# Two attention layers in one kernel: order of the first projections, and of scores and values in some steps

**Profile.** The page is one execution under the profiler, slowest core; times in us unless marked ns, Lnnn a source line. Parts: engine busy times, 40 slices in busy tenths (PEclk is TensorE's granted clock), DMA queues, the critical chain, the costliest instruction groups (busy, mean ns, idle before and its releaser), DMA issues.

```text
span 687.6 us, 15948 instructions
## 1 busy us (share of the span) xinstructions
PE 648.0 (94%) x6428; PEld 187.0 (27%) x6428; DVE 647.2 (94%) x738; ACT 595.2 (87%) x1122; POOL 220.8 (32%) x268
## 2 busy tenths in 40 slices
PE   4689999999999999999999999999999999999993
PEld 2222222222222332322222333322222222222332
DVE  7699999999999988999999998999999999999586
ACT  4548999999999778799999888799999999999880
POOL 6475001111113169882112258894001311111100
PEclk9699999999999999999999999999999999999997
DMA  3605001001013001033002100033102101000020
GB/s 116 208 28 202 24 26 38 25 25 38 25 33 92 4 24 38 25 112 112 29 21 70 54 27 28 10 117 116 37 25 68 60 25 39 24 26 8 9 91 31
DMA packets 19666, 36.28 MB, mean 53 GB/s; under 512 B 6236, under 2 KB 6268, under 8 KB 19592
## 3 DMA queue, kind: packets, MB, share of 16 engines
q1 hardware_dynamic: 13432, 21.55, 9.9%
q0 software_dynamic: 6128, 13.67, 6.0%
q10 hardware_dynamic: 32, 0.03, 0.0%
HBM read 18.66 MB, written 16.11 MB: 51 GB/s over the span
## 4 chain that ended last, share of the span: by engine, by line
PE 78%; DVE 12%; ACT 5%; issue 2%; DMA 1%; POOL 1%; ACTq 0%; DVEq 0%; POOLq 0%
PE PV L546 36%; PE ST L531 32%; DVE NM L809 9%; ACT PT L688 4%; PE MX L494 3%; PE MX L607 1%; ACT E L702 1%; PE ST L593 1%; PE ST L512 1%; PE ST L599 1%; PE MX L630 1%; DVE stats L896 1%; PE MX L620 1%; DVE Z L1043 1%; DMA X<-x 1%
## 5 line engine op out<-in xcount | busy, mean ns | idle before, releaser
L809 DVE TENSOR_REDUCE NM<-MX 128x1 f32<-128x1024 f32 x512 | 584.6, 1212 | 15.7 <-PE MX L494 15.1
L688 ACT ACTIVATE PT<-ST 128x512 f32<-128x512 f32 x1024 | 554.9, 596 | 45.4 <-PE ST L531 30.8
L546 PE MATMUL PV<-PT,VA 128*32 128x256 f32 x4096 | 327.8, 392 | 6.1 <-ACT E L702 5.5
L494 PE MATMUL MX<-STK,STQ 62*128 62x512 bf16 x1024 | 310.3, 386 | 10.2 <-DMA STK<-KB 5.1
L531 PE MATMUL ST<-STQ,STK 64*128 64x512 bf16 x1024 | 309.3, 382 | 0.0
L546 PEld LDWEIGHTS PV<-PT,VA 128*32 128x32 f32 x4096 | 81.3, 108 | 213.7 <-issue 112.2
L531 PEld LDWEIGHTS ST<-STQ,STK 64*128 64x128 bf16 x1024 | 63.3, 93 | 201.5 <-ACT PT L688 173.1
L1063 POOL TENSOR_SCALAR NB<-TM 16x128 bf16<-16x128 f32 x31 | 9.0, 290 | 313.9 <-ACT TM L709 310.4
L494 PEld LDWEIGHTS MX<-STK,STQ 62*128 62x128 bf16 x1024 | 59.9, 94 | 26.5 <-DVE NM L809 18.5
L1135 POOL TENSOR_TENSOR RN<-N,half_neg 128x32 f32<-128x32 f32 x8 | 43.6, 5449 | 0.2
L350 POOL DMA_DIRECT2D STQ<-NB x62 | 34.4, 556 | 9.1 <-POOL NB L1065 9.1
(11 more groups left out here) (134 smaller groups left out, 272.8 us busy)
## 6 DMA issues: line engine op xcount, KB each, us to landing
STQ<-q_parts SPq DMA_DIRECT2D x62, 96.0 KB
STK<-k_parts SPq DMA_DIRECT2D x62, 96.0 KB
q_parts<-QB POOLq DMA_DIRECT2D x9, 256.0 KB, 2.9
q_parts<-QB POOLq DMA_DIRECT2D x3, 768.0 KB, 4.7
k_parts<-KB POOLq DMA_DIRECT2D x9, 256.0 KB, 2.9
k_parts<-KB POOLq DMA_DIRECT2D x3, 768.0 KB, 6.3
head_sums<-E SPq DMA_DIRECT2D x124, 18.0 KB
ON<-head_sums POOLq DMA_DIRECT2D x6, 256.0 KB, 3.6
```

What stands on the lines that cost most here:

```text
L494: done = nc.tensor.matmul(MX[:, use % 2, here], STQ[rows, pm % BUFS, qt * 128:(qt + 1) * 128], STK[rows, pm % BUFS, here], start=True, sto ...
L546: last = nc.tensor.matmul(PV[32 * g:32 * g + 32, cols], VA[:, p // PAIRS % 2, v:v + 32], PT[:, s % 2, j, cols], start=(s == 0 and part == ...
L688: nc.scalar.activation(PT[:, s % 2, j, :], st_bank(use), ACT.Exp).then_inc(st_taken, 1)
L809: nc.vector.tensor_reduce(NM[:, pm % 2, c:c + 1], MX[:, use % 2, :], AX.X, ALU.max, negate=True)\
```

**Starting point.**

- median of 3 runs: 689.51 us (688.51 to 690.47)
- the profiled execution: 689.49 us, span 687.6 us, granted TensorE clock 0.982
- TensorE busy: 648.0 us, 94%
- VectorE busy: 647.2 us, 94%
- ScalarE busy: 595.2 us, 87%
- GpSimd busy: 220.8 us, 32%
- chain that ended last: TensorE 78%, VectorE 12%, ScalarE 5%
- row maxima, L809: 512 x 1212 ns
- exponentials, L688: 1024 x 596 ns

**Reference program.**

```python
x = x + attn(layernorm(x))            # layer 1
x = x + gated_attn(layernorm(x))      # layer 2

def attn(x):
    q, k, v = heads(x @ Wq.T + bq), heads(x @ Wk.T + bk), heads(x @ Wv.T + bv)
    w = softmax(einsum('bhsd,bzhd->bhsz', q, k) / sqrt(8))
    return merge(einsum('bhsz,bzhd->bshd', w, v)) @ Wo.T + bo

def gated_attn(x):
    q, k, v = ...                     # as above, with weights of its own
    q = (q / norm(q) + query_embedding) * softplus(temperature)
    h = merge(softmax(q @ k.T / sqrt(8)) @ v)
    # gates from softmax(h @ Wr.T + br), its top 3 of 15, and softmax(h @ Ws.T + bs)
    return (h * gates.sum(-1)) @ Wp.T + bp
```

**Patch.** The first projections run in the order keys, keys, queries, queries, and the second query half gets a bank of its own. Keys are loaded into the first pair's tile by SyncE alone, queries by GpSimd in two halves, each with its own semaphore; the maxima of query rows 0 to 3 wait for the first half, those of rows 4 to 7 for the second too. The pieces of the second batch move from after rows 0 to 7 of the first pair's maxima to after rows 2 to 7 and after rows 0 and 1 of the next pair's, where two matmuls without use stood (`keep_clock`). ScalarE makes the second bf16 parts of the second batch ahead of its copies of the values. In the loop, a step that carries a piece or has no maxima runs three scores, both value blocks and then the fourth score, in place of two scores, a value block, two scores, a value block.

```diff
@@ -251,22 +251,23 @@
 
 
         first_bank = {("t", 0, 0): ST[:, 0, :], ("t", 0, 1): ST[:, 1, :],
-                      ("q", 0, 0): MX[:, 0, 0:HALF], ("k", 0, 0): MX[:, 1, 0:HALF],
-                      ("q", 0, 1): MX[:, 0, HALF:], ("k", 0, 1): MX[:, 1, HALF:],
+                      ("k", 0, 0): MX[:, 0, 0:HALF], ("k", 0, 1): MX[:, 1, 0:HALF],
+                      ("q", 0, 0): MX[:, 0, HALF:], ("q", 0, 1): ST[:, 0, :],
                       ("v", 0, 0): ST[:, 2, :], ("v", 0, 1): PV[:, :],
                       ("t", 1, 0): ST[:, 0, :], ("t", 1, 1): ST[:, 1, :],
                       ("q", 1, 0): PV[:, :], ("q", 1, 1): ST[:, 2, :],
                       ("k", 1, 0): ST[:, 0, :], ("k", 1, 1): ST[:, 1, :],
-                      ("v", 1, 0): PV[:, :], ("v", 1, 1): ST[:, 0, :]}
+                      ("v", 1, 0): PV[:, :], ("v", 1, 1): ST[:, 2, :]}
         FIRST = list(first_bank)
 
-        BETWEEN = {qt: FIRST[8 + qt:9 + qt] for qt in range(TILES)}
+        BETWEEN = {(0, qt): FIRST[6 + qt:7 + qt] for qt in range(2, TILES)}
+        BETWEEN[1, 0], BETWEEN[1, 1] = FIRST[14:15], FIRST[15:]
 
         x_loaded = [sem(f"x_loaded{b}") for b in range(B)]
         w_loaded = sem("w_loaded")
         ones_ready = sem("ones_ready")
         fill_ready = sem("fill_ready")
-        ld_queries = sem("ld_queries")
+        ld_queries = [sem(f"ld_queries{half}") for half in range(2)]
         ld_first, ld_first_shift = sem("ld_first"), sem("ld_first_shift")
         scaled = sem("scaled")
         small_act = sem("small_act")
@@ -350,16 +351,17 @@
                 eng.dma_start(STQ[r:r + 1, p % BUFS, :], NB[TILES * hh:TILES * (hh + 1), p % 2, part, :])\
                    .then_inc(ld_first_shift if (p, hh) == (0, 1) else ld_m[hh][p % 2], 16)
 
-        def load_first(eng, kind, part):
-
+        def load_first(eng, kind, part, half=None):
+
+            cols = slice(0, S) if half is None else slice(half * HALF, (half + 1) * HALF)
             for c in range(3):
                 for hh in range(2):
                     if MAIN_PARTS[kind][c] == part:
                         rows = slice(HEAD_ROWS * hh + DH * c, HEAD_ROWS * hh + DH * (c + 1))
                         head = slice(DH * hh, DH * (hh + 1))
-                        to, source = ((STQ[rows, 0, :], QB[head, part, :]) if kind == "q" else
-                                      (STK[rows, 0, :], KB[head, 2 - part, :]))
-                        eng.dma_start(to, source).then_inc(ld_queries if kind == "q" else ld_first, 16)
+                        to, source = ((STQ[rows, 0, cols], QB[head, part, cols]) if kind == "q" else
+                                      (STK[rows, 0, cols], KB[head, 2 - part, cols]))
+                        eng.dma_start(to, source).then_inc(ld_first if half is None else ld_queries[half], 16)
 
         def store_main(eng, g, q=True):
 
@@ -430,8 +432,9 @@
             sp.wait_ge(fill_ready, 2)
             sp.wait_ge(k_first, 2)
             load_first(sp, "k", 0)
+            sp.wait_ge(k_second, 2)
+            load_first(sp, "k", 1)
             sp.wait_ge(q_second, 2)
-            sp.wait_ge(k_second, 2)
             store_main(sp, 0)
             store_main(sp, 0, q=False)
             sp.wait_ge(q_third, 1)
@@ -474,18 +477,18 @@
 
         @block.tensor
         def _(pe):
-            def maxima_ready(pm):
+            def maxima_ready(pm, qt):
 
                 if pm == 0:
-                    pe.wait_ge(ld_queries, 6 * 16)
+                    pe.wait_ge(ld_queries[qt // 4], 6 * 16)
                     pe.wait_ge(ld_first, 6 * 16)
                 else:
                     pe.wait_ge(ld_st[pm % BUFS], 64 * (pm // BUFS + 1))
 
             def maxima(pm, qt, hh, kh):
 
-                if qt == 0 and hh == 0 and kh == 0:
-                    maxima_ready(pm)
+                if qt in (0, 4) and hh == 0 and kh == 0:
+                    maxima_ready(pm, qt)
                 use = MX_USE["row", pm, qt, hh]
                 if kh == 0:
                     wait(pe, mx_taken, use - 1)
@@ -495,10 +498,6 @@
                                         STK[rows, pm % BUFS, here], start=True, stop=True)
                 if kh == 1:
                     done.then_inc(mx_ready, 1)
-
-            def keep_clock(to):
-
-                nc.tensor.matmul(to, w["k1"], W[:, W_COLS["k1"][0]:W_COLS["k1"][0] + HALF], start=True, stop=True)
 
             def turn_maxima(pm):
 
@@ -573,7 +572,11 @@
                         scores(p, s, j)
                         if p + ahead < ALL_PAIRS:
                             maxima(p + ahead, qt, j // 2, j % 2)
-                        if at % 2 == 1:
+                        if (p, s) >= FREE_STEP or extra_at(p, s):
+                            if at == 2:
+                                values_before(p, s, 0)
+                                values_before(p, s, 1)
+                        elif at % 2 == 1:
                             values_before(p, s, at // 2)
                     for kind, g, n in extra_at(p, s):
                         extra(kind, g, n)
@@ -636,24 +639,25 @@
             pe.wait_ge(scaled, 2)
             for kind, g, n in FIRST[:8]:
                 tile(kind, g, n, first_bank[kind, g, n]).then_inc(first_full, 1)
-            for qt in range(TILES):
+            def first_rows(pm, qt):
+
                 for hh, kh in ((0, 0), (0, 1), (1, 0), (1, 1)):
-                    maxima(0, qt, hh, kh)
-                for kind, g, n in BETWEEN.get(qt, []):
+                    maxima(pm, qt, hh, kh)
+                for kind, g, n in BETWEEN.get((pm, qt), []):
                     if kind == "q":
                         pe.wait_ge(v_ready, 2)
                     elif kind == "v":
-                        pe.wait_ge((q_first, k_first)[n], 3)
+                        pe.wait_ge(q_first, 3 + n)
                     tile(kind, g, n, first_bank[kind, g, n]).then_inc(first_full, 1)
+
+            for qt in range(TILES):
+                first_rows(0, qt)
             pe.wait_ge(q_first, 4)
             turn_maxima(0)
-            pe.wait_ge(v_full, 2)
             pe.wait_ge(k_first, 4)
             for qt in range(AHEAD):
-                for hh, kh in ((0, 0), (0, 1), (1, 0), (1, 1)):
-                    maxima(1, qt, hh, kh)
-                if qt + 1 < AHEAD:
-                    keep_clock(PV[:, :])
+                first_rows(1, qt)
+            pe.wait_ge(v_full, 2)
             for p in range(ALL_PAIRS):
                 pair(p)
             pe.wait_ge(mx_taken, len(MX_USE))
@@ -757,14 +761,13 @@
             for full, (kind, g, n) in enumerate(FIRST[:6]):
                 act.wait_ge(first_full, full + 1)
                 act_extra(kind, g, n, src=first_bank[kind, g, n])
-                if (kind, n) == ("k", 0):
+                if (kind, n) == ("k", 1):
+                    act_extra("k second", 0, 0)
+                elif (kind, n) == ("q", 0):
+                    act_extra("k second", 0, 1)
                     act_extra("q second", 0, 0)
-            for name, n in (("k second", 0), ("q second", 1), ("k second", 1)):
-                act_extra(name, 0, n)
-
-            act.wait_ge(fill_ready, 2)
-            act.wait_ge(k_second, 2)
-            load_first(act, "k", 1)
+            act_extra("q second", 0, 1)
+
             act.wait_ge(small_ready, 2)
             nc.scalar.activation(soft[:, 1:2], soft[:, 0:1], ACT.Exp, scale=-1.0).then_inc(small_act, 1)
             act.wait_ge(small_act, 1)
@@ -775,6 +778,10 @@
             for full, (kind, g, n) in enumerate(FIRST):
                 if g == 0:
                     continue
+                if (kind, n) == ("v", 0):
+                    for name in ("q second", "k second"):
+                        for half in range(2):
+                            act_extra(name, 1, half)
                 act.wait_ge(first_full, full + 1)
                 src = first_bank[kind, g, n]
                 here = slice(n * HALF, (n + 1) * HALF)
@@ -789,9 +796,6 @@
                     act.wait_ge(first_rest, REST)
                 if kind != "v":
                     act_extra(kind, g, n, src=src)
-            for name in ("q second", "k second"):
-                for n in range(2):
-                    act_extra(name, 1, n)
 
             for p in range(ALL_PAIRS):
                 pair(p)
@@ -996,7 +1000,6 @@
                 maximum(0, qt)
             split_first()
 
-            dve.wait_ge(v_full, 1)
             for qt in range(AHEAD):
                 maximum(1, qt)
             dve.wait_ge(small_act, 2)
@@ -1213,10 +1216,11 @@
                              1.0).then_inc(ones_ready, 1)
             norm(1, 1)
             pool.wait_ge(fill_ready, 2)
-            pool.wait_ge(q_first, 2)
-            load_first(pool, "q", 0)
-            pool.wait_ge(q_second, 2)
-            load_first(pool, "q", 1)
+            for half in range(2):
+                pool.wait_ge(q_first, half + 1)
+                load_first(pool, "q", 0, half)
```

(2 more changed lines are left out.)

**Outcome.** The kernel now needs 2.3% more time.

The changed kernel took 705.45 us (704.6 to 706.92) against 689.51 us beside it; the ratio is 1.0229 (1.0208 to 1.0251). The span of the profiled execution went from 687.6 to 702.7 us, 15.1 us more.

| stretch | before, us | after, us | difference |
|---|---|---|---|
| start to pair 9 (opening, and pairs without pieces) | 218.69 | 222.39 | +3.70 |
| pairs 9 to 12, pieces of the third segment | 86.99 | 91.88 | +4.89 |
| pairs 13 to 16 and 21 to 29, no pieces | 238.10 | 238.09 | -0.01 |
| pairs 17 to 20, pieces of the fourth segment | 87.00 | 91.89 | +4.89 |
| pairs 30 and 31, to the last step | 35.83 | 37.33 | +1.50 |

What follows compares the result with a forecast made beforehand. VectorE was to pace the opening after its wait for first maxima; TensorE, VectorE and ScalarE were near full in the loop, TensorE on most of the chain. Gains of 2.4 us (opening) and 1.5 us (loop) gave 685.6 us, range 682.0 to 689.0.

Steps and rivals of the forecast that it cites:

- one return from values to scores falls away, 0.1 us in about 30 steps: Loop, 27 steps with a piece and the last ten without maxima: a score after values costs 0.32 us, after a score 0.21.
- 1.5 us of gain: Loop: some 3 us saved by fewer returns to scores, counted as 1.5 because VectorE may idle awaiting the second maximum.
- The rival I named, 0.4 us of VectorE's starvation in 19 steps, 7.6 us: Loop steps whose piece VectorE takes: the late fourth score starves VectorE, giving about 694.7 us; chance of slower 0.09.
- The chance of 0.09 for a slower kernel: Whole kernel: chance given to a slower result, against 0.74 for faster and 0.17 for no change.
- keys first, 1.1 us sooner: Opening: with both key halves first, SyncE issues six transfers from near 15.6 to about 20.0 us, worth 1.1 us.
- the gaps of 0.78 and 0.96 us fall away: Opening: second-batch transposes no longer follow the first and second row of maxima, where VectorE idled; 1.7 us more gained.
- where I had put 0.4 us: Opening: the last key block comes later and may hold up the next pair's maxima for about 0.4 us.
- the chain is VectorE's, so the gain lasts: Opening to the loop: VectorE sets the chain, so the opening's 2.4 us gain should last.

**Why the prediction was wrong.**

I forecast 685.6 us, 4 us faster; the kernel took 705.45 us, 15.9 us slower.

- **Main cause.** The order in the loop. With the order in the loop put back alone, and the changed opening kept, the kernel took 692.85 us: 12.6 of the 15.9 us. In the order of before, a value block stands between the second and the third score of a step. Just there TensorE would have to wait, since the third score and the scores behind it of which VectorE takes a maximum (the third half maximum) need the buffers that ScalarE and VectorE free last, and the block fills that wait. Without it TensorE stands, and as soon as the buffer is free it has value blocks and a piece to do while the other two engines have nothing in stock. A step with a value piece became a ring of 3.85 us (before 3.30), and one with a transposed piece took 3.06 us (before 2.80). With both value blocks put ahead of the third score, the loop lost 5.2 us instead of 11.3. How much of the loss belongs to VectorE's buffer and how much to ScalarE's stays open.
- **The step that failed first: 'one return from values to scores falls away, 0.1 us in about 30 steps'.** The saving exists: with both value blocks ahead of the third score, a step with a rotated query took 2.67 us instead of 2.80. But I counted TensorE's work, and not where in its order TensorE waits. The loop from pair 9 to the last step became 11.3 us longer, where I had booked 1.5 us of gain.
- **The rival I named, 0.4 us of VectorE's starvation in 19 steps, 7.6 us: the right side, but only part of the mechanism.** I put it down to the second maximum of a step being complete late, behind both value blocks. That costs per step about what I had named, but in other steps: ten steps right behind a piece of VectorE's took 0.41 us more each on average, 4.1 us in all (2.83 and 3.04 us behind a value and a rotation piece, before 2.50 and 2.52). They took the same with both blocks ahead of the third and fourth score, where that maximum is as late, and 2.46 and 2.47 us with a block on either side of the fourth score. But lateness alone isn't the loss: with both blocks ahead of the third score the two fullest pairs lost 0.99 us instead of 3.20, and with three scores, a block, the fourth score and a block, where only one block is in the way, the kernel still took 703.15 us. The greater part is the missing block ahead of the third score.
- **Nor is it VectorE's pieces alone.** Transposes wait in the same way for the score banks, and the steps without maxima took 2.40 us instead of 2.13, because a third score there waits for the last exponential of the step before, 1.00 us of values follow it, and only then comes the fourth score. The chance of 0.09 for a slower kernel was far too small for a path whose rows were before me: three engines near full, two maxima buffers and three score banks.
- **Opening, 'keys first, 1.1 us sooner'.** Between the two traces it was 0.3 us (23.44 to 23.14 us), and in five other kernels with the same loads these maxima started at 23.54 to 23.86 us: no gain is shown. Keys left in time, but the queries became the last to land: their first half is the third block through ScalarE, and a halved transfer takes GpSimd as long to issue as a whole one, 6.37 us for twelve where it had 3.31 us for six.
- **Opening, 'the gaps of 0.78 and 0.96 us fall away'.** They moved with the pieces: 0.78 and 1.67 us. I had put both down to transposes, but the second followed a query piece, and still does; its two matmuls took 2.07 us both times, so that they don't show why that gap grew. The granted clock from 23 to 45 us was 0.65, below the 0.74 of before: of the two levels, 1.2 and 2.4 GHz, TensorE had more of the lower one. In that stretch it ran 48 matmuls, before 64. Whether this made the gap isn't shown. The last key block did hold up the next pair's maxima: VectorE waited 0.29 us for them at 46.82 us, where I had put 0.4 us.
- **Opening, 'the chain is VectorE's, so the gain lasts'.** What the moved pieces set off came instead: the values of the second batch, and all that GpSimd does behind them, run 6 us later, and its residual bias now holds up a small VectorE operation (`head_scale`), 1.86 us instead of 0.43. With the pieces, and the two matmuls that made way for them, put back, and the loop of before, the kernel took 690.59 us and that operation 0.43 us again. It makes up 1.4 us of the 3.7 us that the opening lost; 1.3 us were lost before, up to the first exponential (51.57 to 52.85 us), and for the rest no cause is shown.

In the trace the loss of 15.1 us of span splits into 3.7 us in the opening, 9.8 us in the eight pairs with pieces and 1.5 us in the last two pairs.

**What to carry to other kernels.**

In a program that runs in order, ask of every instruction which buffer it takes and who frees that buffer last; work that needs no buffer is worth most just ahead of the instruction that would have to wait. Saving a turn between two kinds of work (0.13 us here) is lost several times over if it takes that filler away. And moving a piece later moves all that hangs on it on other engines: look at what that work will then run beside.

**What the runs showed of the hardware.**

VectorE's `head_scale`, 128 x 1 elements from two operands in SBUF, ended with GpSimd's operation in three placements. After the change GpSimd ran two additions of 2.35 us each from 53.26 us, so that the first ended at 55.61, and `head_scale` ended at 53.77 + 1.86 = 55.63. With the pieces back GpSimd ended at 51.16 + 2.12 = 53.28, and `head_scale` at 52.87 + 0.43 = 53.30. With the loop's order undone alone it was 56.35 against 54.00 + 2.34 = 56.34. The like operation right behind it, one operand less, took 0.15 us after the change, beside GpSimd's second addition; `head_scale` costs what is left of GpSimd's operation. By the Trainium skill, SBUF — State Buffer, section 'Who interferes with whom', a VectorE instruction with two inputs in SBUF contends with a GpSimd instruction that reads SBUF; by its section 'SBUF: two separate sides', whichever of the two starts first keeps the ports that they share for its whole length. The traces agree: in each of the seven kernels `head_scale` ended within 0.02 us of the GpSimd operation that it ran beside.
